# Expert layer: scattering token rows into slot order in the sorting block, instead of gathering them

**Trace summary.** How to read it: one execution, slowest core, us unless ns; L and a number is a source line. 1 busy time by engine, 2 the same in 40 slices (tenths; PEclk the granted TensorE clock), 3 DMA queues, 4 the chain that set the end, 5 groups by cost and what they waited for, 6 DMA issues and landing times. The chain is left out here.

```text
span 1951.2 us, 34270 instructions
## 1 busy us (share of the span) xinstructions
PE 1741.9 (89%) x11722; PEld 1460.2 (75%) x11722; DVE 1167.8 (60%) x2605; ACT 967.6 (50%) x2519; POOL 489.7 (25%) x536
## 2 busy tenths in 40 slices
PE   7999997897799999999973999999999966778987
PEld 6666654556688888888862888888888964667775
DVE  6688883897556556566546555555555547623334
ACT  2588874784445545445531445444454425334443
POOL 4133322335111111111111111111111110455653
PEclk7799996998899999999996999999999967889999
DMA  4111123102100101000002001001000051432336
GB/s 145 57 35 35 36 78 100 44 2 90 45 12 12 44 1 45 12 11 1 1 28 83 12 1 33 12 12 34 1 12 1 1 123 54 150 90 92 108 121 222
DMA packets 48867, 97.38 MB, mean 50 GB/s; under 512 B 7419, under 2 KB 29099, under 8 KB 47717
## 3 DMA queue, kind: packets, MB, share of 16 engines
q1 hardware_dynamic: 39975, 72.44, 12.1%
q0 software_dynamic: 7584, 21.37, 3.7%
q10 hardware_dynamic: 1144, 1.40, 0.2%
HBM read 73.85 MB, written 20.97 MB: 49 GB/s over the span
## 5 line engine op out<-in xcount | busy, mean ns | idle before, releaser
L1887 ACT ACTIVATE da_prob<-da_prob,da_nb,d_rqs 128x128 f32<-128x128 f32 x256 | 123.3, 483 | 260.3 <-DVE da_nb L2147 260.3
L1887 ACT ACTIVATE hold_wq<-hold_wq,ca_nb,c_rqs 128x128 f32<-128x128 f32 x256 | 123.4, 483 | 234.1 <-DVE ca_nb L2147 234.1
L712 DVE TENSOR_REDUCE a_mx<-a_s 128x2 f32<-128x512 f32 x256 | 164.9, 680 | 43.8 <-PE a_s L584 41.0
L503 ACT ACTIVATE a_prob<-a_s 128x512 f32<-128x512 f32 x256 | 146.7, 601 | 62.6 <-PE a_s L604 61.5
L1949 POOL TENSOR_TENSOR hold_wq<-hold_wq,ca_rsum 128x512 f32<-128x512 f32 x64 | 66.7, 1043 | 426.7 <-DVE ca_rsum L2152 426.7
L1949 POOL TENSOR_TENSOR da_prob<-da_prob,da_rsum 128x512 f32<-128x512 f32 x64 | 66.6, 1041 | 422.9 <-DVE da_rsum L2152 422.9
L1959 PE MATMUL da_qk<-d_xTh,da_wqkv_h 128*128 128x512 f32 x256 | 106.5, 416 | 6.7 <-DVE da_wqkv_l L2098 6.7
L604 PE MATMUL a_s<-a_qs,a_ks 32*128 32x256 f32 x512 | 99.8, 355 | 10.7 <-ACT a_prob L503 9.7
L2159 DVE SCALAR_TENSOR_TENSOR ca_oT_l<-ca_oT,ca_bv,ca_oT_h 128x512 fp32r<-128x512 f32 x64 | 48.0, 751 | 94.6 <-ACT ca_oT_h L1901 94.6
L2997 PE MATMUL t_y<-mw_down,t_hTs 88*128 x316 | 86.7, 398 | 17.5 <-ACT t_hTs L2932 17.5
L1961 PE MATMUL da_qk<-d_xTh,da_wqkv_l 128*128 128x512 f32 x256 | 101.8, 398 | 0.0
(11 more groups left out here) (456 smaller groups left out, 5681.4 us busy)
## 6 DMA issues: line engine op xcount, KB each, us to landing
w_all<-slot_results SPq DMA_DIRECT2D x16, 512.0 KB, 7.1
mw_raw<-in_d_expert_w SPq DMA_DIRECT2D x16, 352.0 KB
a_heads<-a_osb SPq DMA_DIRECT2D x124, 32.0 KB
a_wraw<-a_heads SPq DMA_DIRECT2D x31, 128.0 KB, 2.1
mw_down<-in_d_expert_d SPq DMA_DIRECT2D x1, 2816.0 KB
token_rows<-mw_rows SPq DMA_DIRECT2D x1, 2176.0 KB
hold_wk<-in_c_wkT SPq DMA_DIRECT2D x1, 2064.0 KB
hold_wq<-in_c_wqT SPq DMA_DIRECT2D x1, 2064.0 KB
```

The costliest lines, as they stand in the source:

```text
L503: act.activation(prob[:, w % PR, :, :], s2_bank(w)[:, :, :], ACT.Exp, scale=1.0 / A_ROOT)\
L712: dve.tensor_reduce(mx[:, b % 2, :, h], s1_bank(b, u)[:, :, :], AX.X, ALU.max)\
L1887: ins = act.activation(prob[:, p, b, :], prob[:, p, b, :], ACT.Exp, bias=nb[:, p, b:b + 1], scale=rqs[:, r:r + 1], accum_out=sums[:, p, b: ...
```

**Starting point.**

- time, median of 3: 1955.36 us (1953.89 to 1955.6)
- profiled execution: its time, its span: 1953.03 us, 1951.2 us
- mean granted TensorE clock: 0.933
- TensorE products, busy: 1741.9 us (89%)
- VectorE, busy: 1167.8 us (60%)
- ScalarE, busy: 967.6 us (50%)
- GpSimd, busy: 489.7 us (25%)
- a 128 KB transfer from memory (`a_wraw`), issue to landing: 2.1 us
- software DMA queue (GpSimd's): 7584 packets, 21.37 MB
- hardware DMA queue (SyncE's): 39975 packets, 72.44 MB

**Computes.**

```python
x2 = rmsnorm(hid, ln2_w).reshape(-1, h)               # 2048 tokens x 256
probs = jax.nn.softmax(x2 @ gate_w.T, axis=-1)        # 16 experts
top_w, top_i = jax.lax.top_k(probs, TOPK)             # 4 of 16
top_w = top_w / jnp.sum(top_w, axis=-1, keepdims=True)
wfull = jnp.sum(jax.nn.one_hot(top_i, E) * top_w[..., None], axis=1)
gu = jnp.einsum('th,eih->tei', x2, w1)                # hidden width 176 per expert
g, u = (gu[..., :I], gu[..., I:])
down = jnp.einsum('tei,ehi->teh', _silu(g) * u, w2)
routed = jnp.einsum('te,teh->th', wfull, down)
shared = (_silu(sg) * su) @ sh_down_w.T               # sg, su from x2 @ sh_gu_w.T
return hid + (routed + shared).reshape(b, s, h)
```

**Modification.** The address of each pair is used directly: 64 scatters (16 batches, 4 choices each), issued by GpSimd in the sorting block, write each token row, with 16 weights and 16 result places, to its slots in memory. `locate`, `name`, `find` and `identify` are gone; eight operations on VectorE work out the result places ahead of the units. Between pairs of scatters GpSimd waits for products of the shared expert (`u_psum`, `acc_psum`), for 40 of the 64. SyncE loads the tiles from memory, once all scatters have landed and in the loop's block, up to 37 tiles ahead. In the loop VectorE picks the result place beside the weight (two operations more per tile). The slots are filled with zeros, 11.6 MB, during the attention of this layer. The loads of the saved input are issued between those of the tiles. Slots that no pair has now send their results each to a row of their own.

```diff
@@ -1821,6 +1819,11 @@
                       .then_inc(ld_o, 16)
 
                 load(0)
+                if blank is not None:
+                    slots, fill, filled = blank
+                    wide = fill.shape[1]
+                    flat = slots.rearrange("r c -> (r c)").rearrange("(n c) -> n c", c=wide)
+                    sp.dma_start(flat, fill.broadcast_to([flat.shape[0], wide])).then_inc(filled, 16)
                 with sp.Fori(1, QUADS) as i:
                     load(i)
...
 PAIRS_ALL = BATCHES * TOKENS * TOPK
 SLOT_TILES = PAIRS_ALL // P + EXPERTS - 1
-ROW = DIM + EXPERTS
-X_OWN, X_LOOSE = BATCHES, 16
-X_EARLY, X_AHEAD, X_BUFS = 24, 34, 44
+AIM = DIM + EXPERTS
+ROW = AIM + EXPERTS
+X_OWN, X_LOOSE, X_RAW = BATCHES, 9, 12
+X_BUFS = X_OWN + X_LOOSE + X_RAW
 X_SEMS = 8
 HALF_HID = EXPERT_HID // 2
 W_COLS = KT * 2 * EXPERT_HID
 D_COLS = 2 * DIM
 EARLY, SHARED, BEFORE = 5, 9, 12
 RAW_BUFS = 5
-IN_FLIGHT = 3
+IN_FLIGHT = 4
...
@@ -2299,11 +2305,17 @@
     def fetched(self, eng, t):
         eng.wait_ge(self.x_in[t % X_SEMS], 16 * (t // X_SEMS + 1))
 
-    def gather(self, pool, slots, t, behind):
-        if t >= behind:
-            self.fetched(pool, t - behind)
-        pool.indirect_dma_start(self.tile(t), None, slots[:, :],
-                                bass.IndirectOffsetOnAxis(self.ids[:, t:t + 1], 0)).then_inc(self.x_in[t % X_SEMS], 16)
+    def place(self, pool, slots, n):
+        k, b = divmod(n, BATCHES)
+        if n >= IN_FLIGHT:
+            pool.wait_ge(self.placed[n % IN_FLIGHT], 16 * (n // IN_FLIGHT))
+        c = TOPK * b + TOPK - 1 - k
+        pool.indirect_dma_start(slots[:, :], bass.IndirectOffsetOnAxis(self.slot[:, c:c + 1], 0), self.rows[:, b, :],
+                                None).then_inc(self.placed[n % IN_FLIGHT], 16)
+
+    def all_placed(self, eng):
+        for k in range(IN_FLIGHT):
+            eng.wait_ge(self.placed[k], 16 * (BATCHES * TOPK // IN_FLIGHT))
 
     def split_hi(self, act, big, e):
         act.wait_ge(self.ld_e[e % RAW_BUFS], 16 * (e // RAW_BUFS + 1))
...
@@ -2425,19 +2426,16 @@
             def _(sp):
                 sp.dma_start(wb[:, :], ln2.broadcast_to([P, DIM])).then_inc(ld_n, 16)
                 sp.dma_start(raw_g[:, :, :], gate_w).then_inc(ld_g, 16)
-                sp.dma_start(cons[:, :], consts[:, 0:P + BATCHES * TOPK]).then_inc(ld_c, 16)
-                sp.dma_start(steps[:, :], consts[:, P + BATCHES * TOPK:]).then_inc(ld_c, 16)
+                sp.dma_start(cons[:, :], consts[:, 0:P + BATCHES]).then_inc(ld_c, 16)
+                sp.dma_start(steps[:, :], consts[:, P + BATCHES:P + BATCHES + EXPERTS * EXPERTS + TABLE]).then_inc(ld_c, 16)
                 sp.dma_start(g[:, :], gate.broadcast_to([P, 1])).then_inc(ld_t, 16)
                 sp.dma_start(raw_gu[:, :], gu_w).then_inc(ld_s, 16)
                 sp.dma_start(raw_d[:, :], down_w).then_inc(ld_s, 16)
                 for n in range(RAW_BUFS):
                     first.load(sp, n)
                 sp.dma_start(first.down[:, :], first.w2).then_inc(first.ld_d, 16)
-                sp.wait_ge(meta_ready, 1)
-                sp.wait_ge(xn_ready, BATCHES)
-                sp.dma_start(slots[1:1 + BATCHES * TOKENS, :].rearrange("(g p b) c -> p g b c", g=GROUPS, b=GB),
-                             rows[:, :, :].rearrange("p (g b) c -> p g b c", b=GB))\
-                    .then_inc(rows_stored, 16)
+                sp.dma_start(first.spill[:, :], consts[:, P + BATCHES + EXPERTS * EXPERTS + TABLE:])\
+                  .then_inc(first.ld_spill, 16)
                 for n in range(RAW_BUFS, EXPERTS):
                     sp.wait_ge(first.w_lo, n - RAW_BUFS + 1)
                     first.load(sp, n)
@@ -2454,11 +2452,20 @@
                 pool.tensor_tensor(rstd[:, :], var[:, :], half[:, :], ALU.pow).then_inc(rstd_ready, 1)
 
                 pool.wait_ge(filled, 16)
-                pool.wait_ge(rows_stored, 16)
-                pool.wait_ge(turned_psum, PAIRS)
-                pool.wait_ge(ids_ready, 1)
-                for n in range(X_EARLY):
-                    first.gather(pool, slots, n, IN_FLIGHT)
+                pool.wait_ge(xn_ready, BATCHES)
+                pool.wait_ge(slot_ready, 1)
+                pool.wait_ge(meta_ready, 2)
+                n = 0
+                for t in range(PACED, UNITS_S):
+                    first.place(pool, slots, n)
+                    first.place(pool, slots, n + 1)
+                    pool.wait_ge(u_psum, t + 1)
+                    first.place(pool, slots, n + 2)
+                    first.place(pool, slots, n + 3)
+                    pool.wait_ge(acc_psum, t - 1)
+                    n += 4
+                for k in range(n, BATCHES * TOPK):
+                    first.place(pool, slots, k)
 
             @block.tensor
             def _(pe):
...
@@ -2499,15 +2506,6 @@
                                        stop=(b == BATCHES - 2), skip_group_check=True)
                     mm.then_inc(c_psum, 1)
 
-                def find(b):
-                    pe.wait_ge(lane_ready, b + 1)
-                    pe.wait_ge(named_ready, b + 1)
-                    for k in range(TOPK):
-                        mm = pe.matmul(f_ps, in_lane[:, b % DEEP, k, :], named[:, b % DEEP, k, :],
-                                       start=(b == 0 and k == 0), stop=(b == BATCHES - 1 and k == TOPK - 1),
-                                       skip_group_check=True)
-                    mm.then_inc(found_psum, 1)
-
                 def gates_and_values(t):
                     (g_, j), p = divmod(t, SH_TILES), t % 2
                     r, c = slice(0, width(j)), slice(SH_ROWS * j, SH_ROWS * j + width(j))
...
-                chained(dve.tensor_scalar(tile_of[:, :, :], first4[:, :, 0:TOPK], 1.0 / P, -64.5 / P, ALU.mult, ALU.add))
-                chained(dve.tensor_scalar(tile_of[:, :, :], tile_of[:, :, :], ROUND, None, ALU.add))
-                chained(dve.tensor_scalar(tile_of[:, :, :], tile_of[:, :, :], ROUND, None, ALU.subtract))
-                chained(dve.scalar_tensor_tensor(lane_of[:, :, :], tile_of[:, :, :], -float(P), first4[:, :, 0:TOPK],
-                                                 ALU.mult, ALU.add))
-
-                def locate(b):
-                    after(dve, found_psum, b - DEEP + 1)
-                    dve.tensor_tensor(in_lane[:, b % DEEP, :, :], lane_of[:, b, :].unsqueeze(2).broadcast_to([P, TOPK, P]),
-                                      lanes.unsqueeze(1).broadcast_to([P, TOPK, P]), ALU.is_equal).then_inc(lane_ready, 1)
-                    after(dve, named_ready, b - 1)
-                    dve.tensor_tensor(in_tile[b % 2], tile_of[:, b, :].unsqueeze(2).broadcast_to([P, TOPK, TABLE]),
-                                      times.unsqueeze(1).broadcast_to([P, TOPK, TABLE]), ALU.is_equal).then_inc(tile_ready, 1)
-
-                def identify():
...
-                    chained(dve.scalar_tensor_tensor(wanted[:, 1, :], wanted[:, 0, :], 0.5, wanted[:, 1, :],
-                                                     ALU.is_ge, ALU.mult))
-                    chained(dve.tensor_tensor(first.dest[:, :], wanted[:, 1, :], trash, ALU.add))
+                dve.tensor_scalar(first.slot[:, :].rearrange("p (b k) -> p b k", b=BATCHES), first4[:, :, 0:TOPK], -1.0, None,
+                                  ALU.add).then_inc(slot_ready, 1)
+                above = [wb[:, :], stairs[:, :, :].rearrange("p a b -> p (a b)"), sel[:, :, :].rearrange("p b e -> p (b e)")]
+                above = [a.rearrange("p (b e) -> p b e", b=BATCHES) for a in above]
+                for k in range(TOPK - 1):
+                    ins = dve.tensor_tensor(above[k], first4[:, :, k:k + 1].broadcast_to([P, BATCHES, EXPERTS]), place[:, :, :],
+                                            ALU.is_gt)
+                chained(ins)
+                chained(dve.tensor_tensor(above[0], above[0], above[1], ALU.add))
+                chained(dve.tensor_tensor(above[0], above[0], above[2], ALU.add))
+                chained(dve.scalar_tensor_tensor(above[0], above[0], float(PLANE), place[:, :, :], ALU.mult, ALU.subtract))
+                chained(dve.tensor_tensor(above[0], above[0],
+                                          cons[:, P:P + BATCHES].unsqueeze(2).broadcast_to([P, BATCHES, EXPERTS]), ALU.add))
+                dve.tensor_tensor(rows[:, :, AIM:ROW], above[0], chosen[:, :, :], ALU.mult).then_inc(meta_ready, 1)
 
                 for t in range(UNITS_S):
                     hidden(t)
-                    if t < GROUPS:
-                        locate(GB * t)
-                        locate(GB * t + 1)
                     if t >= 1:
                         rest_hid(t - 1)
-                    if t < GROUPS:
-                        locate(GB * t + 2)
-                        locate(GB * t + 3)
-                    if t == GROUPS:
-                        identify()
                     if t >= SH_TILES + 1 and t % SH_TILES == 1:
```

(76 more changed lines are left out.)

71 lines of the change are left out of this document (9 added, 62 removed).

**Forecast.** Before, TensorE, weight splits and weight transfers bounded the sorting block, TensorE the loop; after, GpSimd's scatters end the block. Loop start 9 us later, loop unchanged: 1955.4 + 9 = 1964 us, range 1948 to 1980, 8 times in 10.

**Effect.** The edit saved 0.73% of the run time.

The kernel after took 1938.7 us (median of ten runs, 1936.02 to 1939.93), the kernel before beside it 1953.14 us: a ratio of 0.9927, with a 95% interval of 0.9914 to 0.994. It is faster, by about 14 us; the prediction was 1964 us, slower. The profiled execution after has a span of 1936.3 us (its own time 1938.18 us), 14.9 us less than the span before.

The account below looks back on a forecast made before the run.

Parts of the forecast that it names:

- in the loop GpSimd loses its gathers, but it was no bottleneck: Loop behind the sorting block: GpSimd's lost gathers were taken to matter little, with the loop put at no change.
- no change within 3 us: Loop behind the sorting block: its time was put at no change, within 3 us, with TensorE as its bound.
- the strongest way to the other side: Loop: 17.5 us of waits vanish with the gathers, scatters end on time, 1946 us; faster by over 0.2% had 0.22.
- all faster outcomes: Whole kernel: faster than before by over 0.2%, given a chance of 0.22.
- the scatters end the sorting block: Sorting block: GpSimd issues 64 scatters at 1.28 us each, from about 1628.5 to about 1713 us, and ends the block.
- 15 to 18 us: Sorting block: without the one-hot work TensorE is through the shared expert some 15 to 18 us sooner.
- the start of the loop: Between sorting block and loop: scatter landing and first load about 2 us each, block change about 1; start 9 us later.

**Why the prediction was wrong.**

**The main cause of the outcome.** The change takes 45 indexed gathers out of the running loop (and ten more ahead of its first results), and each of the 45 cost the loop 0.55 to 0.7 us. From the first results' scatter to the last it was 210.4 us before and 182.7 us after. With only these 45 replaced by contiguous loads in the kernel before, all else as it was, that stretch fell to 185.8 us and the kernel took 1930.7 us (0.9864 of the kernel before). With the gathers put back into the kernel after it took 1966.7 us (1.0077). The two runs show it from either side. The whole sum is: products start 17.2 us later, 5.4 us of that come back at the loop's head, the loop is 27.7 us shorter, and 1 us is added behind it, 14.9 us less.

**The step that failed: "in the loop GpSimd loses its gathers, but it was no bottleneck", so no change within 3 us.** The loop gained 27.7 us. The premise about GpSimd's time holds as far as it was tested: with GpSimd made to compute at the same places for nearly as long (1.36 us between two results' scatters, against 1.59 us with a gather), the kernel took 1936.7 us, no slower than the kernel after. The conclusion does not follow: an engine with time to spare can still slow the others by the kind of instruction that it issues. The prediction had the right sign of it in hand. It named 17.5 us of TensorE's waits for the turned hidden rows, caused by the gathers, as the strongest way to the other side, with 1946 us, but gave all faster outcomes together a chance of only 0.22. After the change that wait is 1.2 us. As a size the 17.5 us would not have been right either: 4.9 us of them lie at the loop's head, and between the first and the last results' scatter TensorE's idle time fell by 15.8 us, from 22.4 to 6.6 us, with 11.9 us less of busy time for as many products beside it. The second part, lower clock behind a stop among it, was in no term.

**What could have been read.** The loop of the kernel before has its own control. Its last tiles have no gathers, since all rows have been fetched, and go at 2.27 us each; with gathers it is 2.69 us. From 1730 to 1915 us TensorE was busy 165 of 185 us, so 20 us stood still in a loop that was called bounded by TensorE. What a tile costs without gathers was not asked.

**What was right: the scatters end the sorting block.** The predicted start and length of the 64 scatters of token rows were near. They were put at 1628.5 to about 1713 us, 64 at 1.28 us. They ran from 1629.0 to 1717.8 us, 64 in 88.8 us, 1.39 us each. Twelve between 1646 and 1680 us took 1.16 to 1.86 us instead of 0.96 us, 5.4 us in all; SyncE was issuing the last eleven loads of expert weights at that time, which no run separates. The waits for the shared expert's products held them once at most, for 1.6 us. In the profiled execution TensorE stood idle for 50.3 us, from 1676.0 us, since the shared expert was through 27.6 us sooner, not 15 to 18 us. From the first scatter to the end of the shared expert it took 47.0 us there, but 60.0 to 61.8 us in six of the seven other profiled executions with the same 64 scatters, which is 13 to 15 us more. In those it was through some 13 to 15 us sooner than before, near what was predicted. The scatters ended the block in all of them.

**What was mis-sized: the start of the loop.** It was predicted 9 us later and was 17.2 us later (1709.15 to 1726.3 us): 5 us by the scatters, and 8.5 us instead of 5 from the end of the last one's issue to the first product. This miss points to a slower kernel and so only hid a part of the first one. From the end of that issue to the first load, 1717.8 to 1724.15 us, are 6.3 us, in which the scatter lands and the block changes; the load takes 2.1 us, as estimated. This price is real: the kernel before with contiguous loads in its loop, but without the 64 scatters, was faster (1930.7 us, 0.9864 of the kernel before) than the change (1938.7 us, 0.9927). That run loads other rows than it should for 45 tiles, so it is a measure and not a kernel.

**What about the gathers costs.** By the loop's time from first to last results' scatter (182.7 us after the change): not that they are gathers, since one scatter more at each place made it 214.6 us (the kernel took 1970.0 us). Not bytes: gathers of a quarter of the size made it 215.2 us (1969.5 us). Not the queue, nor GpSimd as the issuer: plain loads that it issued at these places cost nothing (1937.9 us). The Trainium skill, "DMA: Bandwidth & Descriptors", section "SWDGE vs HWDGE vs iDMA", lets the issuing engine follow from what the transfer does: plain ones from SyncE or ScalarE, irregular ones from GpSimd. The runs agree with it that the plain tiles may leave GpSimd, but show no gain in that alone; the gain lies in the tiles becoming plain. Not the buffers for results: with eight instead of four, and the gathers put back, it was 214.0 us (1970.1 us). Half as many extra gathers cost 4.6 us in the loop, where all cost 32.5 us. What is left is the issue of indirect transfers itself, when there are many or they come close together; these two were not tested apart. With its gathers GpSimd's issues and the pauses between them filled 6.4 us of the 6.8 us that three tiles take without gathers, so its own queue was nearly full. That this alone held the others is unlikely, since eight result buffers gave nothing back and, as the next lines show, an operation stopped that waits for nothing of GpSimd.

Where it shows is ScalarE. With one scatter more at each place, GpSimd's last issue of a row of four, and ScalarE's next operation:

```profile
1788.74 0.96 POOL L2890 DMA_INDIRECT token_rows<-t_spare,mw_ids  x1 [0.30 <-issue]
```

```profile
1790.67 0.38 ACT L2903 ACTIVATE t_ysb<-t_y 128x256 f32<-128x256 f32 x1 [2.54 <-remote]
```

The down products that it waits for had ended by 1788.5 us. ScalarE goes on 1.0 us after the issue at 1788.74 us has ended. In the kernel before, its gate operation goes on at 1794.59 us, 1.1 us after the end of the last of five issues in a row (1792.52 us, 0.98 us long). Clearest is the head of that loop, with ten gathers in a row: the last issue ends at 1721.9 us, and the gate operation starts at 1723.8 us. By the program it waits only for TensorE's gate and value products and for VectorE's hidden rows, which had ended by 1719.9 and 1716.9 us, and for nothing of GpSimd. With the loop's other gathers replaced but these ten left, it was the same: 1723.95 us, and 1725.8 us. These are four places, and a mechanism is not shown by them.

The same happens in the sorting block, where it cost nothing here. Below is TensorE's work beside the 64 scatters (stretch, length, busy time of TensorE with its products, then the other engines, granted clock, DMA share, GB/s), first in the kernel after, then in the kernel after with GpSimd's additions in the loop, whose sorting block is the same program:

```profile
1629.00:1675.00 46.00, 45.36 (x251) 38.57 (x251) 30.37 (x47) 16.31 (x29) 34.71 (x31) 0.95 0.49 161
```

```profile
1629.00:1675.00 46.00, 38.28 (x215) 32.05 (x214) 23.67 (x38) 11.66 (x20) 34.17 (x34) 0.95 0.48 161
```

In the second ScalarE waited 15.1 us without a named releaser, 11.0 us of them at once, and TensorE had finished the shared expert at 1686.1 us instead of 1676.0 us. Of the eight profiled executions with the 64 scatters six are like it: TensorE finished at 1685.2 to 1689.8 us, 60.0 to 61.8 us after the first scatter instead of 47.0 us. In each of them the scatters still ended later, at 1713.4 us or after. Beside the 24 gathers of the kernel before TensorE also stood once for 6.9 us, from 1688.5 us, with ScalarE idle for 9.6 us. So ScalarE and TensorE stood still beside long rows of indirect transfers in both blocks, with gathers and with scatters, though not in every execution. For the loop the runs show that the transfers are the cause; in the sorting block no run took them away, so there it is not shown. Which part of an indirect issue stops ScalarE stays open.

**What to carry to other kernels.**

Do not price an indirect transfer by the issuing engine's time. Look for stretches of the same loop with and without it, and compare the time of one turn there. Where a loop already has one scatter a turn, fetch its inputs contiguously, even at the price of writing them into order first; but put that writing where something else ends later: here 64 scatters took 1.39 us each and moved the loop's start by 17.2 us, more than half of what the loop gained. Where some indexed transfers must stay, try fewer of them in shorter rows; half the number, never more than three issues back to back, cost 0.2 us each here instead of 0.7 us. All this is from one loop with a period of 2.3 us a tile.

**What the runs showed of the hardware.**

- A second indirect transfer beside the results' scatter cost the loop 0.68 to 0.72 us of its time each (45 in 213.2 to 215.2 us, against 182.7 us), with reads or writes, 1152 or 288 bytes a row. At half the number it was 0.2 us each.
- A plain load of 144 KB kept GpSimd for 0.58 us, an indirect one for 0.95 to 0.98 us and 0.30 us before the next.
- Behind ten gathers in a row ScalarE's next operation started 1.9 us after the last issue had ended, 3.9 us after its inputs were there; plain loads and additions by GpSimd at the loop's places left no such waits.
- Beside 64 scatters in a row TensorE made 251 products in 46 us in the kernel after, but 207 to 222 in six other executions of the same block, with waits of ScalarE of up to 14.8 us that have no named releaser.
- From the end of the last scatter's issue to the first load of what was scattered, in the next block, 6.3 us passed.
- Writing 11.6 MB of zeros took 55.4 us from issue to landing beside the attention and moved its end by 0.6 us at most.
